# The last feed-forward of a four-layer tower in pairs of row tiles, with activations as three bfloat16 parts

**Trace summary.** One profiled execution on the slowest core, in us unless ns is written; L12 is line 12 of the kernel. 1 busy time (PEld: TensorE's weight loads), 2 busy tenths in 40 slices (PEclk: granted clock), 3 DMA queues, 4 the chain that ended last, 5 costly groups with the idle time before them and its releaser, 6 DMA issues. The chain is left out here.

```text
span 1971.3 us, 24518 instructions
## 1 busy us (share of the span) xinstructions
PE 1531.5 (78%) x8404; PEld 899.0 (46%) x8404; DVE 1307.5 (66%) x2524; ACT 974.6 (49%) x1915; POOL 229.0 (12%) x488
## 2 busy tenths in 40 slices
PE   3595557879999997693389899927886949994997
PEld 2363333335555554341264456524554425552565
DVE  5665985458988883759632366578995858755444
ACT  4474973426756664358412366512221616672564
POOL 3000000003323231000000200000000023333000
PEclk9697768969999998897699899968997959997999
DMA  4000003632322200100000000010000464401001
GB/s 99 1 6 14 1 0 126 210 104 68 97 68 74 78 17 25 69 0 0 0 32 0 14 1 1 1 45 0 0 1 28 116 148 67 67 3 43 0 0 43
DMA packets 48307, 82.26 MB, mean 42 GB/s; under 512 B 12013, under 2 KB 35310, under 8 KB 46102
## 3 DMA queue, kind: packets, MB, share of 16 engines
q1 hardware_dynamic: 46422, 77.31, 14.4%
q0 software_dynamic: 768, 2.10, 0.8%
q10 hardware_dynamic: 1008, 1.44, 0.3%
HBM read 59.30 MB, written 21.39 MB: 41 GB/s over the span
## 5 line engine op out<-in xcount | busy, mean ns | idle before, releaser
L868 ACT ACTIVATE l1a_pt<-l1a_st_ps 128x384 f32<-128x384 f32 (+1 forms) x384 | 178.9, 531 | 128.2 <-PE l1a_st_ps L773 126.4
L940 DVE TENSOR_REDUCE l1a_top<-l1a_s_ps 128x2 f32<-128x768 f32 (+3 forms) x256 | 199.7, 820 | 38.0 <-PE l1a_s_ps L753 35.6
L717 POOL TENSOR_SCALAR_AFFINE_SELECT l1a_pt<-l1a_pt 128x256 f32<-128x256 f32 x256 | 101.2, 408 | 500.4 <-ACT l1a_pt L868 500.4
L747 PE MATMUL l1a_s_ps<-l_ks,l_qs 96*128 96x384 bf16 (+3 forms) x512 | 109.8, 319 | 17.5 <-DVE l1a_top L940 9.9
L773 PE MATMUL l1a_st_ps<-l_qs,l_ks 98*128 98x512 bf16 (+3 forms) x512 | 113.7, 303 | 11.2 <-ACT l1a_pt L868 10.1
L868 ACT ACTIVATE l3a_pt<-l3a_st_ps 128x384 f32<-128x384 f32 (+1 forms) x192 | 90.2, 535 | 61.8 <-PE l3a_st_ps L773 60.4
L940 DVE TENSOR_REDUCE l3a_top<-l3a_s_ps 128x2 f32<-128x768 f32 (+3 forms) x128 | 99.8, 821 | 26.7 <-PE l3a_s_ps L753 25.7
L788 PE MATMUL l1a_o_ps<-l1a_pt,l_v 128*32 128x512 f32 (+3 forms) x1024 | 84.1, 448 | 5.1 <-DVE l1a_o L974 5.1
L1390 DVE CUSTOM_DVE_ANT_0 l2a_probs<-l2a_s_ps,bias_table 128x512 f32<-128x512 f32 (+3 forms) x128 | 56.1, 487 | 38.5 <-PE l2a_s_ps L1262 38.1
L747 PE MATMUL l3a_s_ps<-l_ks,l_qs 96*128 96x384 bf16 (+3 forms) x256 | 57.7, 332 | 27.0 <-PEq L240 25.0
L747 PEld LDWEIGHTS l1a_s_ps<-l_ks,l_qs 96*128 96x128 bf16 x512 | 44.5, 101 | 59.0 <-DVE l1a_top L940 20.2
(11 more groups left out here) (473 smaller groups left out, 3584.3 us busy)
## 6 DMA issues: line engine op xcount, KB each, us to landing
l_ks<-k SPq DMA_DIRECT2D x192, 64.0 KB, 2.2
l_qs<-q SPq DMA_DIRECT2D x192, 64.0 KB, 2.3
q<-l1p_parts SPq DMA_DIRECT2D x16, 384.0 KB, 2.8
k<-l1p_parts SPq DMA_DIRECT2D x16, 384.0 KB, 2.9
l_ks<-k SPq DMA_DIRECT2D x48, 128.0 KB, 4.9
l_qs<-q SPq DMA_DIRECT2D x48, 128.0 KB, 7.1
q<-l3p_parts SPq DMA_DIRECT2D x8, 384.0 KB, 4.0
k<-l3p_parts SPq DMA_DIRECT2D x8, 384.0 KB, 6.9
```

Source lines behind the costliest of these rows:

```text
L717: pool.affine_select(out=tiles, in_=tiles, compare_op=ALU.is_ge, fill=0.0, base=0, pattern=[[0, 2], [1, P]], channel_multiplier=-1).then_i ...
L747: ins = pe.matmul(s_ps[:, slot + u, lo:hi], qs[0:ROWS, at[0], at[1], qb * P:(qb + 1) * P], ks[0:ROWS, at[0], at[1], 0:hi - lo], start=(k = ...
L868: act.activation(pt[:, p % NB, i % 2, lo:hi], st_ps[:, n % 3, 0:hi - lo], ACT.Exp).then_inc(exped, 1)
L940: ins = dve.tensor_reduce(col[:, :, qb], s_ps[:, slot:slot + 2, lo:hi], AX.X, ALU.max, negate=True)
```

**Old kernel.**

| what | us |
|---|---|
| time, median of 3 (lowest to highest) | 1972.26 (1969.95 to 1973.02) |
| profiled execution: its time, its span | 1973.1, 1971.3 |
| last statistics of the rows in `ffn3` (L144) | 1785.84 to 1786.09 |
| weights in `ffn3`: magnitudes (L2648), ternary (L1739 to L1741) | 1791.75 to 1796.23, 1797.21 to 1801.02 |
| TensorE busy in 1850 to 1900, and its granted clock | 45.42 of 50, 1.00 |
| VectorE and ScalarE busy in 1850 to 1900 | 26.05, 31.14 |
| one load of an activation table for GELU or the root (L2713, L2717), 16 each | 1.283 |
| the whole output's store, from issue to landing | 7.5 |

**Reference program.**

```python
def _absmean_core(W):
    gamma = jnp.mean(jnp.abs(W)) + EPS
    Ws = W / gamma
    Wq = jnp.sign(Ws) * jnp.minimum(jnp.round(jnp.abs(Ws)), 1.0)
    return (Wq, gamma)
...
def _L3_ffn_ref(x, W_fc, ln_w, ln_b, W_proj):            # x: rows of 256, h: 1024 wide
    h = jnp.einsum('btd,hd->bth', x, absmean(W_fc))
    h = jax.nn.gelu(h, approximate=False)
    h = layernorm(h, ln_w, ln_b)
    return jnp.einsum('bth,dh->btd', h, absmean(W_proj))
...
h = h + _L3_ffn_ref(_layernorm(h, axis=-1), ...)          # the last step of the tower
```

**Modification.** The ternary weights are made in bfloat16 while the third layer's projection runs, shared between ScalarE, VectorE and GpSimd. `ffn3` is unrolled over eight pairs of tiles. Each activation is split into three bfloat16 parts that add up to it (ScalarE copies the first part, VectorE subtracts, ScalarE copies the second, VectorE subtracts the last), and each product is three products with the bfloat16 weights. ScalarE does all of the weighing; roots are taken once for each pair. The second product of a pair is issued two steps after its first. Each pair's rows are stored as soon as they are added. In `ffn1` two small tiles now lie in spare room of another.

```diff
+def project_rows(nc, tag, h, ident, stats, v_all, q_all, k_all, w, wq3):
     with ExitStack() as stack:
...
+        wf = [s.sb("w1f", [P, 2048]), s.sb("w2f", [P, 2048])]
+        sums, total, wscale = s.sb("sums", [P, 2]), s.sb("total", [P, 2]), s.sb("wscale", [P, 2])
+        magic = s.sb("magic", [P, 1])
...
             def _(sp):
...
+                for t, src in zip(wf, (w["w1"], w["w2"])):
+                    sp.dma_start(t[:], src.rearrange("p a b -> p (a b)")).then_inc(w_in, 16)
+            @block.gpsimd
+            def _(pool):
+                pool.wait_ge(summed, 2)
+                pool.partition_all_reduce(total[:], sums[:], P, RADD).then_inc(totalled, 1)
             @block.vector
             def _(dve):
                         ins = norm.tile(dve, xn[:, b % 2, t, :], h, b * TPB + t)
                     ins.then_inc(normed, 1)
+                def scale_weights():
+                    dve.wait_ge(totalled, 1)
+                    dve.memset(magic[:], MAGIC)
+                    dve.tensor_scalar(wscale[:], total[:], 1.0 / (1024 * D), 1e-6, ALU.mult, ALU.add).then_inc(w_scaled, 1)
+                    dve.wait_ge(w_scaled, 1)
+                    dve.reciprocal(wscale[:], wscale[:]).then_inc(w_scaled, 1)
+                def cut_weights(n):
+                    dve.wait_ge(w_raised, n + 1)
+                    dve.tensor_scalar(wf[n][:], wf[n][:], -MAGIC, 1.0, ALU.add, ALU.min).then_inc(w_cut, 1)
+                    dve.wait_ge(w_cut, n + 1)
+                    dve.tensor_scalar(wq3[n][:], wf[n][:], -1.0, None, ALU.max)
                 normalise(0)
                 for n in range(BATCH * PER):
                     if n % PER == 1 and n // PER + 1 < BATCH:
                         normalise(n // PER + 1)
+                    if n == PER + 6:
+                        scale_weights()
+                    if n in (2 * PER + 4, 3 * PER + 4):
+                        cut_weights(n // PER - 2)
                     if n % 2 == 1:
                         to, scale = product_of(n)
                         dve.wait_ge(made, n + 1)
...
+                def magnitude(n):
+                    act.wait_ge(w_in, 32)
+                    act.activation(wq3[n][:], wf[n][:], ACT.Abs, accum_out=sums[:, n:n + 1]).then_inc(summed, 1)
+                def raise_weights(n):
+                    act.wait_ge(w_scaled, 2)
+                    act.activation(wf[n][:], wf[n][:], ACT.Identity, bias=magic[:],
+                                   scale=wscale[:, n:n + 1]).then_inc(w_raised, 1)
                 take_x(0)
                 for n in range(BATCH * PER):
+                    if n in (PER + 1, PER + 3):
+                        magnitude(n % PER // 2)
+                    if n in (2 * PER + 1, 2 * PER + 9):
+                        raise_weights(n % PER // 8)
                     if n % 2 == 0:
                         to, scale = product_of(n)
                         act.wait_ge(made, n + 1)
                         ins.then_inc(y_done, 1)
...
+def ffn3(nc, h, ident, stats, wq, a, out, stored):
     H = 1024
     HT = H // P
+    PAIR = 2 * P
+    NP = NT // 2
     with ExitStack() as stack:
         s = Space(nc, stack, "f3")
         norm = Norm(s, stats)
...
+        w1, w2 = wq[0][:].rearrange("p (k m) -> p k m", k=KT), wq[1][:].rearrange("p (k m) -> p k m", k=HT)
         ln = s.sb("ln", [P, 2, HT])
...
+        xn = s.sb("xn", [P, 2, 2, D])
+        xrest = s.sb("xrest", [P, KT * PAIR])
+        xpart = s.sb("xpart", [P, 2, 3, KT * PAIR], BF16)
+        hid, normed = s.sb("hid", [P, 2, H]), s.sb("normed", [P, 2, H])
+        bn, mv = s.sb("bn", [P, 2, 2, 6]), s.sb("mv", [P, 2, 2])
+        var, std, rstd = s.sb("var", [P, 2]), s.sb("std", [P, 2]), s.sb("rstd", [P, 2])
+        ht = s.sb("ht", [P, 2, HT, PAIR])
+        hpart = s.sb("hpart", [P, 2, 3, HT, PAIR], BF16)
+        f_ps, h_ps = s.ps("f_ps", [P, H]), s.ps("h_ps", [P, 4, SEQ])
+        x_ps, y_ps = s.ps("x_ps", [P, KT * PAIR]), s.ps("y_ps", [P, 2, D])
...
+        def half_of(n):
+            return slice(4 * n, 4 * n + 4)
         with nc.Block() as block:
             @block.sync
             def _(sp):
...
+                sp.dma_start(ln[:], a["L3_ln"]).then_inc(ready, 16)
+                rows = out.rearrange("b (t p) d -> p (b t) d", p=P)
+                for p in range(NP):
+                    sp.wait_ge(added, p + 1)
+                    sp.dma_start(rows[:, 2 * p:2 * p + 2, :], h[:, 2 * p:2 * p + 2, :]).then_inc(stored, 16)
+                sp.wait_ge(stored, 16 * NP)
             @block.vector
             def _(dve):
                 norm.moments(dve)
...
+                def rows(p):
+                    if p >= 2:
+                        dve.wait_ge(x_turned, p - 1)
+                    for t in range(2):
+                        ins = norm.tile(dve, xn[:, p % 2, t, :], h, 2 * p + t)
+                    ins.then_inc(xn_ready, 1)
+                def x_remainder(p):
+                    dve.wait_ge(xhi_ready, p + 1)
+                    dve.tensor_tensor(xrest[:], x_ps[:], xpart[:, p % 2, 0, :], ALU.subtract).then_inc(xrest_ready, 1)
+                def x_last_part(p):
+                    dve.wait_ge(xmid_ready, p + 1)
+                    if p >= 2:
+                        dve.wait_ge(f_done, 2 * (p - 2) + 2)
+                    dve.tensor_tensor(xpart[:, p % 2, 2, :], xrest[:], xpart[:, p % 2, 1, :],
+                                      ALU.subtract).then_inc(xlo_ready, 1)
+                def count(p, t):
+                    n = 2 * p + t
+                    dve.wait_ge(gelu_ready, n + 1)
+                    dve.bn_stats(bn[:, t, 0, :], hid[:, t, 0:SEQ])
+                    dve.bn_stats(bn[:, t, 1, :], hid[:, t, SEQ:H]).then_inc(counted, 1)
+                    dve.wait_ge(counted, n + 1)
+                    dve.bn_aggr(mv[:, t, :], bn[:, t]).then_inc(aggregated, 1)
+                def variance(p):
+                    dve.wait_ge(aggregated, 2 * p + 2)
+                    dve.tensor_scalar(var[:], mv[:, :, 1], LN_EPS, None, ALU.add).then_inc(var_ready, 1)
+                def normalise(p):
+                    dve.wait_ge(std_ready, p + 1)
+                    dve.reciprocal(rstd[:], std[:]).then_inc(inverted, 1)
+                    dve.wait_ge(inverted, p + 1)
+                    dve.wait_ge(h_turned, 4 * p)
+                    for t in range(2):
+                        dve.tensor_scalar(normed[:, t, :], hid[:, t, :], mv[:, t, 0:1], rstd[:, t:t + 1], ALU.subtract,
+                                          ALU.mult).then_inc(normed_ready, 1)
+                def remainder(p, n):
+                    dve.wait_ge(hi_ready, 2 * p + n + 1)
+                    now = ht[:, p % 2, half_of(n), :]
+                    dve.tensor_tensor(now, now, hpart[:, p % 2, 0, half_of(n), :], ALU.subtract).then_inc(rest_ready, 1)
+                def last_part(p, n):
+                    dve.wait_ge(mid_ready, 2 * p + n + 1)
+                    if p >= 2:
+                        dve.wait_ge(y_done, 2 * (p - 2) + 2)
+                    dve.tensor_tensor(hpart[:, p % 2, 2, half_of(n), :], ht[:, p % 2, half_of(n), :],
+                                      hpart[:, p % 2, 1, half_of(n), :], ALU.subtract).then_inc(lo_ready, 1)
+                def add(p):
+                    dve.wait_ge(y_done, 2 * p + 2)
+                    rows = h[:, 2 * p:2 * p + 2, :]
+                    dve.tensor_tensor(rows, rows, y_ps[:], ALU.add).then_inc(added, 1)
+                rows(0)
+                rows(1)
+                x_remainder(0)
+                x_last_part(0)
+                for s in range(NP + 3):
+                    if 0 <= s - 1 < NP:
+                        normalise(s - 1)
+                    if 0 <= s - 2 < NP:
+                        last_part(s - 2, 0)
+                        last_part(s - 2, 1)
+                    if s >= 3:
+                        add(s - 3)
+                    if s + 2 < NP:
+                        rows(s + 2)
+                    if s < NP:
+                        count(s, 0)
+                    if s + 1 < NP:
+                        x_remainder(s + 1)
+                    if 0 <= s - 1 < NP:
+                        remainder(s - 1, 0)
+                        remainder(s - 1, 1)
+                    if s + 1 < NP:
+                        x_last_part(s + 1)
+                    if s < NP:
+                        count(s, 1)
+                        variance(s)
             @block.scalar
             def _(act):
                 norm.root(act)
...
+                def x_first_part(p):
+                    act.wait_ge(x_turned, p + 1)
+                    if p >= 2:
+                        act.wait_ge(f_done, 2 * (p - 2) + 2)
+                    act.activation(xpart[:, p % 2, 0, :], x_ps[:], ACT.Copy).then_inc(xhi_ready, 1)
+                def x_second_part(p):
+                    act.wait_ge(xrest_ready, p + 1)
```

(213 more changed lines are left out.)

**After the run.** Faster: a run takes 2.3% less time than it did.

The changed kernel took 1928.74 us, median of four runs (1926.63 to 1932.09), against 1972.64 us before (median of four, one run more than in the table ahead): ratio 0.9774, 95% interval 0.9758 to 0.9790, 44 us less. The profiled execution took 1926.63 us, its span is 1924.9 us.

A forecast was written before the change was run, and what follows sets the result against it. TensorE was taken to bound the old last stage, ScalarE the new. Head 12, projection -2, steady pairs 25, stores 5, drain -12, first pairs 4: 1972 - 32 = 1940 us, 8 times in 10 between 1922 and 1960.

The forecast's parts named there:

- the steady gain: Last feed-forward, steady pairs: 15.5 us a pair, 3.1 less than before; over eight pairs 25 us go.
- TensorE bounds the stage before: Last stage of the old kernel: TensorE bounds it at 9.30 us a tile, 18.60 a pair, mostly float32 products.
- The split makes ScalarE the bound: Steady pairs after the change: ScalarE needs 13.7 us of work and sets about 15.5 us a pair; TensorE needs 14.5.
- The steady pair: Last stage, each pair: 13.7 us of ScalarE work plus about 1.7 us waiting for the last statistics, about 15.5 us.
- The head: Start of the last stage: weight work before the first product goes, an estimated 4.5 us remain, about 12 us saved.
- The projection's charge of 2 us: Third layer's projection: weight work of roughly 8 us on ScalarE and 5 on VectorE beside float32 products costs 2 us.
- The end: After the last addition: store and closing took 8.2 us; storing by pairs saves about 5 us.
- The longer drain: Last pair of the last stage: it drains through a longer chain of splits, about 12 us more than one tile.
- 4 us because the first pairs run without the later stages' work: Start of the last stage's loop: first pairs lack the later stages' work, so 4 us more are saved.
- The rival, bfloat16 products at 0.381 us and more waits: Last stage: TensorE needs 20.7 us a pair, about 23 with waits, giving 1980 us; chance of slower 0.05.

**Why the prediction was right, and where its sizes were off.**

The time, 1928.7 us, lies in the forecast range of 1922 to 1960; the likeliest value, 1940, gave 32 us of the 44. The main cause of the outcome is that the last feed-forward no longer stops TensorE: neither for weights at its head nor, in every tile, for the next rows. With both of these and float32 products the kernel took 1931.8 us already. The bfloat16 split, on which the forecast put the steady gain, brings the smaller part; that the forecast came near owes something to this gain, which it had not named.

- **TensorE bounds the stage before: right, but half told.** Of 9.30 us a tile the float32 products take 3.70 and 3.47. The rest is turning and about 0.8 us of waits for the next tile's addition, normalising and copying, in that order, which the forecast did not name. Keeping float32 products but preparing each pair's rows a step ahead took a pair from 18.60 to 15.96 us with TensorE never idle, and the kernel to 1931.8 us. Taking that preparation ahead away again gave 18.56 us a pair, later 20.26, and 1966.1 us. So the order, not the number format, carries the pairs' first 2.6 us: 1.7 us of waits, and most of the rest from products that take 3.43 us instead of 3.70 where no wait precedes them.
- **The split makes ScalarE the bound: right.** TensorE's work falls to 12.9 us a pair (14.5 in the forecast), ScalarE's rises to 13.3. Leaving out a third of the products left a pair at 14.14 us; one more copy on ScalarE made it 14.91.
- **What the split is worth: less than the pairs suggest.** It shortens a pair from 15.96 to 14.13 us, but the first pair waits 2.7 us longer for its parts. From the row statistics to the last addition the trace is 8.2 us shorter than with float32 pairs. The medians differ by 3.1 us (1931.8 against 1928.7), the ratios to the old kernel timed beside each by 5 us (0.9799 against 0.9774), and their intervals overlap, so its worth lies somewhere between nothing and 9 us. What the split would bring in the old order, one tile a turn with the waits left in, was not run.
- **The steady pair, the step that was mis-sized.** The forecast took 13.7 us of ScalarE work and added 1.7 us of waiting for the last statistics before each root, 15.5 us. Measured: 13.33 us of work and 0.8 of idle, 14.13 us. The table load for the root runs while VectorE is still at the statistics, so only 0.50 us of that wait is left. 1.4 us over eight pairs is 11 us, most of the 12 (by the medians) to 14 (by the two traces) that the sum missed.
- **The head: right, 12 us forecast.** First product 16.5 us after the row statistics before, 5.0 after: 11.5 us. With the weights put back at the head the kernel took 1940.0 us, 11.3 more by the medians and 14.5 by the two traces from the row statistics on. The trace has a further part in the old kernel that the forecast missed: one normalising instruction lasted 5.00 us (0.41 usually) until GpSimd had made the second matrix ternary.
- **The projection's charge of 2 us: too high.** From its first product to the start of its last copy it took 86.7 us before and 87.0 after; the extra work fits into idle time of ScalarE and VectorE.
- **The end: right.** Storing by pairs was forecast at 5 us and takes 5.6 off the stretch behind the last addition. The longer drain was put at 12 us; from the last root to the end of the last addition it is 19.2 us against 8.6 for one tile, 10.6.
- **4 us because the first pairs run without the later stages' work: not so, and made up for by luck.** The first roots follow each other at 14.14 and 15.17 us, no faster than the steady 14.13. What the loop gained beside its steady pairs and its drain is 5.0 us, about what the old kernel lost to the 5.00 us normalising instruction.
- **The rival, bfloat16 products at 0.381 us and more waits: not so.** Twelve products of 512 columns take 2.75 us, 0.23 each.

By the traces this stage is 47.3 us shorter. Each part by the run that takes it back alone: about 14.5 for the weights out of the head (some 3 of it a VectorE instruction held by GpSimd), 8 net for the split, 5.5 for the store. If the parts add up, about 19 are left for rows that are ready ahead and for the longer hold in the old kernel; by the float32 pairs the order is worth eight times 2.64, 21 us. Taking the order back alone cost more, 31 us from the row statistics on, as TensorE's clock then fell as well (5.40 us instead of 3.70 for the first products of four pairs). The hold in the old kernel is read from its trace alone.

**What to carry to other kernels.**

Before you reduce an engine's work, ask what it waits for between two pieces of it: here preparing the next rows one step ahead gave 2.6 of the 4.5 us that a pair gained, and cutting TensorE's work afterwards, from 15.96 to 12.9 us a pair, handed the bound to the engine that had to do the splitting. Work that depends on no activation, such as weights, belongs in an earlier stage whose bound is another engine. Where a wait follows a table load, look how much of it sticks out behind the load: here 0.50 us of 1.7.

**What the hardware showed that was not expected.**

A long GpSimd instruction held some VectorE instructions until it ended, and not others: with the weights at the head an addition on 128x2 elements took 3.06 us instead of 0.17 and ended at 1818.28 with GpSimd's cut (1818.26), while the statistics ahead of it ran at their usual 0.69 and 0.21 us beside the same cut. The Trainium skill ("SBUF — State Buffer", section "Who interferes with whom") says that GpSimd shares a port pair with VectorE which an instruction holds to its end, and that `tensor_scalar` is among those which can ask for it. The trace agrees: the held instruction is a tensor_scalar. So is the one that was held in the old kernel:

```profile
1812.89 5.69 POOL L1741 TENSOR_SCALAR f_w<-f_w 128x2048 f32<-128x2048 f32 x1
...
1813.73 5.00 DVE L156 TENSOR_SCALAR f_xn<-h,f_ln_mean,f_ln_rstd 128x256 f32 x1 [0.37 <-DVE f_normed L2673]
```

Not every one is held: in the old kernel a tensor_scalar on 128x1 elements took its usual 0.15 us at 1811.76, beside GpSimd's step before (1805.67 to 1812.81).

TensorE's clock fell after some waits and not after others of the same length: with rows not prepared ahead, the products behind a 2.7 us stretch with 0.66 us of work ran at a granted 1.00 once and at 0.68 in the next pairs, 5.40 us instead of 3.70. A wait can so cost more than its own length. At the stage's start the clock also differed between two kernels with the same instructions up to there: the second group of twelve products took 2.75 us at 1.00 in the changed kernel and 4.45 us at 0.63 in the one that stores all rows at the end. The Trainium skill ("TensorE: Matmul & The Clock Gate", section "What's actually happening") says that the gate goes by how busy TensorE has recently been; the rows fit that, but do not tell when it falls.
